# State space stage: GpSimd's sums of neighbours of the first layer's input in step 31 instead of step 64

### What is the reference?

```python
def _ssm_layer(x, A_log, Dp, W_dbc, W_dt, b_dt):
    A = -jnp.exp(A_log)
    dbc = jnp.einsum('ble,ce->blc', x, W_dbc)
    delta, Bm, Cm = jnp.split(dbc, [DT_RANK, DT_RANK + N_STATE], axis=-1)
    delta = jax.nn.softplus(jnp.einsum('blr,er->ble', delta, W_dt) + b_dt)
    dA = jnp.exp(delta[..., None] * A)
    dBx = (delta * x)[..., None] * Bm[:, :, None, :]
    ...
    _, hs = jax.lax.associative_scan(combine, (dA, dBx), axis=1)
    y = jnp.einsum('blen,bln->ble', hs, Cm)
    return y + Dp * x
for i in range(NUM_LAYERS):
    x = _ssm_layer(x, A_log[i], D[i], W_dbc[i], W_dt[i], b_dt[i])
    if i < NUM_LAYERS - 1:
        b, l, d = x.shape
        x = x[:, :l // 2 * 2].reshape(b, l // 2, 2, d).mean(axis=2)
```

### What does the change do?

`keep1` leaves the front of the group that begins in the second layer's steps and goes behind the second layer's chain, in the group that begins with the first layer's steps. The order of the counts (`ORDER`) and what each layer's first step and the loads of `y_nat` wait for follow it. By the same delays `keep1` then stands in step 31, the third layer's last sums (`last`) stay in step 33, and the next pair's chain begins in step 64 with `turn`, each of its later operations but the first `turn` one or two steps sooner than before; its last one stands in step 109 instead of 111.

```diff
--- before.py
+++ after.py
@@ -79,7 +79,7 @@
          "lastout": 1, "stack": 1, "xload": 1}
 AFTER = {("low", "rest"): 3, ("low", "b"): 3, ("stack", "b"): 0, ("xload", "middle"): 1, ("laststore", "laststore"): 1, ("keep", "mean"): 3, ("last", "last"): 1}
 START = (2, 62)
-FOLLOWS = ("keep2", "last", "keep1")
+FOLLOWS = ("keep2", "keep1", 0)
 NOT_BEFORE = {("last", ("last", 0)): 14}
 
 
@@ -87,7 +87,7 @@
 
     return AFTER.get((earlier, later), DELAY.get(later, 0))
 
-ORDER = (("keep2", 2), (1, 1), ("last", 3), (2, 2), ("keep1", 0), (0, -1))
+ORDER = (("keep2", 2), (1, 1), ("keep1", 0), ("last", 3), (2, 2), (0, -1))
 ITERATIONS = PAIRS + 3
 
 
@@ -232,12 +232,11 @@
 
 
     ahead = {0: [], 1: []}
-    for kind in ("keep2", 1, "last", 2):
+    for kind in ("keep2", 1, "keep1", "last", 2):
         if runs(i, kind):
             ahead[0] += [(kind, s) for s in CHAINS[kind]]
-    for kind in ("keep1", 0):
-        if runs(i, kind):
-            ahead[1] += [(kind, s) for s in CHAINS[kind]]
+    if runs(i, 0):
+        ahead[1] += [(0, s) for s in CHAINS[0]]
     mains = [(stage, 0, s) for stage in range(LAYERS) if has(i, stage) for s in range(STEPS[stage])]
 
     ahead_of_time = [(0, -1, s) for s in range(LEAD)] if has(i + 1, 0) else []
@@ -453,7 +452,7 @@
 
             sets = [(g * SETS[stage] + w) for w in range(SETS[stage])]
             in_dram = [fixed(sp, store_count(i, stage, n)) for n in sets]
-            used = fixed(sp, chain_before(i, "last" if stage == 0 else "keep1"))
+            used = fixed(sp, chain_before(i, "last" if stage == 0 else 0))
 
             if t == 0:
                 for n, count in zip(sets, in_dram):
```

### Where does the old version spend its time?

The page is one execution under the profiler, slowest core; times in us unless marked ns, Lnnn a source line. Parts: engine busy times, 40 slices in busy tenths (PEclk is TensorE's granted clock), DMA queues, the critical chain, the costliest instruction groups (busy, mean ns, idle before and its releaser), DMA issues. The chain is left out here.

```text
span 8432.3 us, 130398 instructions
## 1 busy us (share of the span) xinstructions
PE 6224.7 (74%) x43472; PEld 2543.4 (30%) x43472; DVE 7239.9 (86%) x7069; ACT 5486.1 (65%) x11398; POOL 6265.6 (74%) x4108
## 2 busy tenths in 40 slices
PE   5677777777777777777777777777776577778888
PEld 1222222222222222222222222222222255543333
DVE  6799999999999999999999999999997588865555
ACT  4567777777777777777777777777776455543333
POOL 4789899899988898989989898999886455520000
PEclk7778888888888888888888888888877699989989
DMA  5788888888888888888888888888886444430000
GB/s 164 236 279 284 282 285 278 277 293 283 286 285 279 286 285 281 288 280 281 288 286 286 280 283 282 283 284 280 283 285 221 143 128 130 128 81 7 8 7 7
DMA packets 979395, 1937.89 MB, mean 230 GB/s; under 512 B 583763, under 2 KB 666900, under 8 KB 978820
## 3 DMA queue, kind: packets, MB, share of 16 engines
q1 hardware_dynamic: 930500, 1918.43, 69.9%
q10 hardware_dynamic: 48320, 12.29, 0.8%
HBM read 1459.60 MB, written 438.45 MB: 225 GB/s over the span
## 5 line engine op out<-in xcount | busy, mean ns | idle before, releaser
L700 DVE TENSOR_TENSOR_SCAN h<-ps_d,b_x 128x750 f32<-128x750 f32 (+1 forms) x3584 | 5863.6, 1698 | 473.0 <-ACT ps_d L608 275.6
L608 ACT ACTIVATE ps_d<-ps_d,decay 128x750 f32<-128x750 f32 (+2 forms) x6144 | 3507.8, 639 | 1705.6 <-PE ps_d L825 1687.4
L737 POOL TENSOR_TENSOR b_x<-b_x,b_in 128x750 f32<-128x750 f32 x2048 | 3290.6, 1646 | 388.1 <-DMA b_x<-u_rows 259.3
L825 PE MATMUL ps_d<-stack,pick 128*128 128x238 bf16 (+6 forms) x9728 | 2087.0, 327 | 1203.0 <-DVE h L700 1171.9
L740 POOL TENSOR_TENSOR b_x<-b_x,b_in 128x750 f32<-128x750 f32 (+1 forms) x1536 | 2473.7, 1646 | 468.5 <-DMA b_x<-u_rows 466.9
L854 PE MATMUL ps_y<-h,c_out 128*32 128x256 f32 x21504 | 1904.6, 440 | 313.2 <-ACT y_sb L626 300.3
L825 PEld LDWEIGHTS ps_d<-stack,pick 128*128 128x128 bf16 x9728 | 757.7, 105 | 2851.5 <-DVE h L700 2276.7
L626 ACT ACTIVATE y_sb<-ps_y 128x512 f32<-128x512 f32 (+1 forms) x1408 | 854.4, 607 | 113.2 <-PE ps_y L854 107.6
L854 PEld LDWEIGHTS ps_y<-h,c_out 128*32 128x32 f32 x21504 | 488.8, 116 | 1110.9 <-ACT y_sb L626 582.4
L1689 POOL TENSOR_TENSOR root_ffn<-root_ffn,power_ffn 125x3 f32<-125x3 f32 x32 | 27.2, 852 | 710.1 <-DVE root_ffn L1002 710.1
L1652 DVE TENSOR_TENSOR weighted<-ps_m,active 128x375 f32<-128x375 f32 x512 | 257.5, 545 | 303.2 <-ACT active L1534 297.4
(11 more groups left out here) (168 smaller groups left out, 5544.1 us busy)
## 6 DMA issues: line engine op xcount, KB each, us to landing
b_x<-u_rows SPq DMA_DIRECT2D x1536, 750.0 KB, 5.5
y_scratch<-y_sb SPq DMA_DIRECT2D x384, 768.0 KB, 6.9
b_x<-u_rows SPq DMA_DIRECT2D x256, 748.0 KB, 6.3
spread<-rel_sc SPq DMA_DIRECT2D x128, 423.0 KB
y_scratch<-y_sb SPq DMA_DIRECT2D x128, 384.0 KB, 4.5
pos<-spread SPq DMA_DIRECT2D x128, 280.5 KB
stack<-part SPq DMA_DIRECT2D x96, 187.5 KB, 6.9
y_nat<-y_scratch SPq DMA_DIRECT2D x1024, 12.0 KB, 4.1
```

The source lines that it names most:

```text
L608: last = act.activation(d, d, ACT.Exp, scale=decay[:, stage, e:e + 1])
L700: dve.tensor_tensor_scan(h[:, g % 2, place * wide:(place + 1) * wide], ps_d[:, d_slot(stage, s), 0:wide], b_x[:, slot, half:half + wide], ...
L737: last = pool.tensor_tensor(b_u, b_u, b_in[0][:, 0:n], ALU.mult)
L825: last = pe.matmul(to[:, a:b], pick[:, r, :], stack[stage][:, q, a - j * n:b - j * n], start=True, stop=True)
```

### How fast was the old version?

| | before |
|---|---|
| time, median of 3 runs | 8416.97 us (8406.96 to 8422.1) |
| the profiled execution, its own time | 8434.11 us |
| its span in the trace | 8432.3 us |
| VectorE busy | 7239.9 us, 86% |
| GpSimd busy | 6265.6 us, 74% |
| TensorE matmuls busy | 6224.7 us, 74% |
| ScalarE busy | 5486.1 us, 65% |
| chain operation `keep` on GpSimd | 64 times, 491 to 818 ns |

### Did it help?

The edit hardly moved the run time (+0.33%).

The changed kernel takes 8441.32 us (median of 7 runs, 8432.94 to 8460.67) against 8421.5 us for the kernel before in the same session (7 runs, 8405.27 to 8426.09). The ratio is 1.0033, with a 95% interval of 1.002 to 1.0046: 17 to 39 us slower. The profiled execution took 8453.58 us, its span in the trace is 8451.8 us. One number ahead of the prediction has to be corrected: the next pair's chain ends in step 107 after the change and in step 109 before it (not 109 and 111); it is two steps sooner, as said there.

The account below looks back on a forecast made before the run. VectorE was taken to bound the kernel, its state space scans taking 5863.6 us. 32 rounds times (3.27 less 0.5) gave 89 us, of which 75 us was kept: 8342 us, range 8300 to 8400 us.

Parts of the forecast that it names:

- TensorE doesn't wait, and the 3.27 us on the path should go: Step 64's turn no longer waits 6.33 us for GpSimd's sums, so VectorE's scan of step 65 no longer starts 3.27 us late.
- The next pair's chain also ends two steps earlier, which I price at nothing: Next pair's chain, begun by the turn in step 64: it ends two steps earlier, at no cost or gain.
- I take 0.5 us per round: Steps 31 to 34: TensorE's last sums may wait about 1 us for the moved operation; mostly slack, 0.5 us per round charged.
- the slack that the forecast counted on: Steps 31 to 34: most of TensorE's possible 1 us wait and an input term 0.8 us later was to be absorbed.
- Some comes back as waits for the input loads: Around step 64 the input loads are late anyway, so of 89 us gained only 75 us is kept.
- The stated way to be slower: Loads hold VectorE at step 65 instead of the turn; steps 31 to 34 cost 1 us per round: 8450 us; slower 0.06.

### Why the forecast of a faster kernel was wrong

**The outcome and its main cause.** The change did two things: it moved GpSimd's sums from step 64 to step 31, and, by the way in which the chains' delays count on, it started all but the first operation of the next pair's chain one or two steps sooner. The second part is the main cause of the slower kernel. Done alone, with the sums left in step 64, it cost 85 us (8509.88 against 8424.64 us, ratio 1.0109). The first part alone, with the chain held where it was, made the kernel 33 us faster (8391.64 us, ratio 0.9966). Together: 8441.32 against 8421.5 us, 0.33% slower. In the traces the two parts nearly add up: 2.79 us more and 1.50 us less per round make 1.29 us, and 1.13 us was measured. The medians do so less well, 52 against 20 us, and why is open.

**"TensorE doesn't wait, and the 3.27 us on the path should go": right.** The way from the scan of step 64 to that of step 66 fell from 6.63 to 3.30 us, in a mean over 28 rounds of one trace each, as all times per round here.

**"The next pair's chain also ends two steps earlier, which I price at nothing": the step that failed.** Only the chain's end was looked at, not what its beginning meets. In steps 67 to 72 TensorE works off the first layer's last segments, two per step, and ScalarE copies each pair. Both halves of `z` and `zout` now fall into these steps, where one half lay behind them before, and ScalarE's passes over 750 columns start in step 73 instead of 75. The timelines of ScalarE and TensorE in the changed kernel show the queues: the last copy (L625) and the two passes of the second `zout` (L556, L557) stand ahead of a decay (L607), and then TensorE waits for VectorE and for ScalarE, its clock falls, and the same 8 matmuls take 1.08 instead of 0.64 us.

```profile
3376.92 0.60 ACT L625 ACTIVATE y_sb<-ps_y 128x512 f32<-128x512 f32 x1
3377.42 0.56 ACT L556 ACTIVATE t_decay<-ps_r,b_dt 128x366 f32<-128x366 f32 x1
3377.87 0.57 ACT L557 ACTIVATE t_relu<-ps_r,b_dt 128x366 f32<-128x366 f32 x1
3378.31 1.02 ACT L607 ACTIVATE ps_d<-ps_d,decay 128x375 f32<-128x375 f32 x2
```

```profile
3379.24 0.64 PE L853 MATMUL ps_y<-h,c_out 128*32 128x256 f32 x8
3381.21 0.73 PE L824 MATMUL ps_d<-stack,pick 128*128 128x375 bf16 x3 [1.34 <-DVE h L699]
3383.19 1.08 PE L853 MATMUL ps_y<-h,c_out 128*32 128x256 f32 x8 [1.25 <-ACT y_sb L625]
```

The copy, the two passes and the decay (0.60, 0.56, 0.57 and 1.02 us) keep ScalarE for 2.41 us, and a scan takes 1.7 us, so the decay comes late, and with a ring of three in `ps_d` VectorE soon feels it. Before the change, in the same round, four decay instructions lay between that copy and those passes:

```profile
3373.78 0.62 ACT L626 ACTIVATE y_sb<-ps_y 128x512 f32<-128x512 f32 x1
3374.26 1.98 ACT L608 ACTIVATE ps_d<-ps_d,decay 128x375 f32<-128x375 f32 x4
3376.08 0.64 ACT L557 ACTIVATE t_decay<-ps_r,b_dt 128x366 f32<-128x366 f32 x1
```

 Steps 72 to 80 took 15.99 us instead of 13.74 us; with the chain alone sooner, 15.77 us; with the chain back, 13.55 us. With only the turns sooner and everything from `z` on set back, they took 13.70 us and the whole kernel 8370.02 us (ratio 0.9941 to 8417.21 us): the later operations are the cause of this loss, and the turns do no harm there. Granted clock in steps 74 to 78: 0.61 to 0.67 in the kernels with the collision, 0.87 to 0.97 without. How much of the 2.25 us is the queues and how much the lower clock that followed them was not separated.

**"I take 0.5 us per round" for the hold in steps 31 to 34: mis-sized.** It measured 1.15 us (steps 32 to 38: 11.61 against 10.46 us), 37 us over 32 rounds. TensorE waits some 1.4 us for the sums (39.4 us over 29 times), and behind that wait it still has the three last sums and the segments to do, at a mean granted clock of 0.61 in these steps (0.62 before). So the wait reaches VectorE, whose idle time for decays in these steps goes from 0.54 to 1.18 us, and the slack that the forecast counted on isn't there. With the next pair's chain held back, and the sums cut to 8 of 375 columns, the steps fell from 11.53 to 10.79 us: about two thirds of the hold is the length of the operation.

**"Some comes back as waits for the input loads": something came back, for another reason.** With the chain held back, steps 66 to 72 still took 12.74 us against 11.23 us. They ran at the lower clock (a granted 0.57 of 2.4 GHz in steps 66 to 68, where the kernel before had 0.90), as VectorE reaches them 3.3 us sooner while the clock comes back at about the same time. Three extra matmuls in each of steps 58 to 65 kept the clock up there (0.88 in steps 64 to 66, 0.80 in steps 66 to 68), and the steps took 11.46 us. The input loads had a small part: VectorE's waits for input terms stayed at 0.74 and 0.78 us per round in steps 64 to 66, and over the whole launch rose from 188.3 to 208.6 us.

**The sum, redone per round.** Forecast: 3.27 less 0.5 us of gain, of which 75 us in all were to stay. Measured: 3.33 of gain, less 1.15, 1.03 and 2.25 us, and 0.04 us elsewhere: 1.13 us longer, 31.6 us over the 28 rounds. The spans of the two traces differ by only 19.5 us, as the fourth round begins 8.0 us sooner in the changed kernel and the end gives 4 us back; the timed runs say 17 to 39 us. The range of 8300 to 8400 us held no room for a loss in the part that had been priced at nothing. The stated way to be slower, 8450 us, came near the measured 8441 us by luck: its hold of a full 1 us in steps 31 to 34 did come (1.15 us), but its loads did not hold VectorE at step 65, so the turn's 3.3 us were gained, and the chain's collision, which it didn't name, spent them. Priced by steps, the same reasoning would have sent the reader to the right kernel: all four kernels tried that have the sums in step 31 and the chain's later operations in their old place took 8364 to 8392 us, and are faster than before (8417 and 8425 us).

### What carries over to other kernels?

When the place of one operation is set by a chain of delays, moving it moves everything behind it: list which operations change step, and for each step that receives work add up what every engine has to do there. A pause of 3 us that goes is worth 3 us only if the engines behind it have the time to use; ask for the engine's load in the steps that follow, at the clock that it will then have. And test the two halves of such a change apart; here one was a gain and the other a larger loss.

### What did the runs show of the hardware?

TensorE's lower clock around step 64 didn't come from its pause there. Before the change TensorE stood idle for 6.33 us ahead of the turn. In that round the granted clock was 1.00 until about 0.2 us after the pause began, and then 0.50, that is 1.2 of 2.4 GHz, for 10.2 us. Without the pause, with TensorE's matmuls busy for 7.70 of 10.10 us, it was 0.50 for about as long. The windows view (columns as above) shows the 3.4 us ahead of the pause, the pause, and the whole stretch at the lower clock; the last line is that stretch after the change:

```profile
3349.00:3352.40 3.40, 1.72 (x15) 0.49 (x13) 3.40 (x3) 2.88 (x6) 2.61 (x2) 1.00 1.04 338
3352.50:3358.50 6.00, 0.00 (x0) 0.00 (x0) 4.13 (x3) 0.78 (x2) 4.52 (x5) 0.50 1.01 394
3352.50:3362.70 10.20, 4.14 (x28) 2.37 (x28) 5.61 (x4) 3.37 (x8) 8.72 (x7) 0.50 0.78 308
```

```profile
3357.50:3367.60 10.10, 7.70 (x45) 3.58 (x49) 9.60 (x7) 6.96 (x14) 9.45 (x7) 0.50 1.01 344
```

In the mean over 28 rounds the clock fell 0.9 us after the pause began (from 1.0 us before it to 3.3 us after), and the stretch at 1.2 GHz lasted 9.8 us with the pause and 9.3 us without it. The Trainium skill (TensorE: Matmul & The Clock Gate, "HAM oscillation — how this bites in real kernels") holds that a long wait of TensorE between bursts of matmuls brings the clock down, and advises a loop order without such waits, so that it stays up. Here the trace doesn't bear out the hope that one would draw from it: taking the pause away left the clock at 0.50 in steps 64 to 66 (0.51 before).

What changed is where the low stretch lies among the steps. The clock is back 7.1 us after the start of the scan of step 64 with the pause, and 6.3 us without it. With the pause VectorE spends 6.63 us of that on steps 64 and 65; without it, 3.30 us, and steps 66 and 67 fall into the rest. So the granted clock of steps 66 to 68 is 0.90 before and 0.59 after, though the time at the lower clock is no longer.

What did keep the clock up was more work in the steps before: with the next pair's chain held back, three extra matmuls of 512 columns in each of steps 58 to 65 raised it from about 0.50 to 0.88 in steps 64 to 66, and the kernel, with more work in it, was not slower (8364.19 us, 0.9939 of the kernel before; without them, on another chip, 8391.64 us and 0.9966).
